# A new order of a head's attention work, and the causal mask added on VectorE

## What was changed

The mask product is taken out of `score`. The constant mask becomes 128 x 512 (384 columns of zeros, then the triangle), and one VectorE operation adds it to a tile's scores in PSUM and gives each row's maximum. The steps of TensorE, VectorE and ScalarE are written in a new order; `queries` is split in two, `query_rope` in three, and the reciprocal is split off `normalize`. The block of zeros that is stored into the experts' input is 64 columns wide instead of 128.

```diff
-                nc.tensor.matmul(ps[:, S0 + i, i * P:(i + 1) * P], t["ident_b"][:, :], t["mask"][:, :], start=False,
-                                 stop=False, skip_group_check=True)
...
-                nc.vector.reduce_max(mx[:, par, i:i + 1], ps[:, S0 + i, 0:(i + 1) * P], AX.X).then_inc(mx_ready, 1)
+                scores = ps[:, S0 + i, 0:(i + 1) * P]
+                nc.vector.tensor_tensor_reduce(scores, scores, t["mask"][:, (TT - 1 - i) * P:], 1.0, MASKED, ALU.add,
+                                               ALU.max, mx[:, par, i:i + 1]).then_inc(mx_ready, 1)
...
-        zeros = sb("zeros", [P, P])
+        zeros = sb("zeros", [P, HZ])
...
+                             zeros[:, :].unsqueeze(1).to_broadcast([P, XS_SLOTS // B * (H // HZ), HZ])).then_inc(blank_stored, 16)
```

TensorE's step, without the step that projects a group out (before, then after):

```diff
-                for i in range(0 if out else TT):
-                    if i == TT - 1 and not last:
-                        queries(b, k + 1, (j + 1) % 2)
-                    if not first:
-                        turn_probs(b, k - 1, (j - 1) % 2, i, after_out=(j == 1 and i == 0))
-                    if not tail:
-                        score(b, k, j % 2, i, first)
...
+                if not last:
+                    rope_query(b, k + 1, new)
+                if not tail:
+                    score(b, k, cur, 0, first)
...
+                    if not first:
+                        turn_probs(b, k - 1, old, 0)
+                    if not tail:
+                        score(b, k, cur, 1, first)
+                    if not first:
+                        turn_probs(b, k - 1, old, 1)
+                    if not tail:
+                        score(b, k, cur, 2, first)
+                    if not first:
+                        turn_probs(b, k - 1, old, 2)
+                        turn_probs(b, k - 1, old, 3)
+                    if not last:
+                        content_query(b, k + 1, new)
+                    if not tail:
+                        score(b, k, cur, 3, first)
                 if not first:
                     context(b, k - 1)
```

VectorE's step (after; before, each tile's `probs_low`, `maxima` and the `normalize` of the tile ahead followed each other, with `query_rope` ahead of the last tile and the context's low part at the end):

```diff
+                    if not first:
+                        probs_low(b, k - 1, 0)
+                    if not tail:
+                        maxima(b, k, cur, 0)
+                        maxima(b, k, cur, 1)
+                    if not first:
+                        probs_low(b, k - 1, 1)
+                    if not tail:
+                        invert(b, k, cur, 0)
+                        normalize(b, k, cur, 0)
+                    if not last:
+                        rope_full(b, k + 1)
+                    if not first:
+                        probs_low(b, k - 1, 2)
+                    if not last:
+                        rope_high(b, k + 1, new)
+                    if not first:
+                        probs_low(b, k - 1, 3)
+                    if not tail:
+                        maxima(b, k, cur, 2)
+                        maxima(b, k, cur, 3)
+                        invert(b, k, cur, 1)
+                        normalize(b, k, cur, 1)
+                        invert(b, k, cur, 2)
+                    if not last:
+                        query_low(b, k + 1, new)
+                    if not tail:
+                        normalize(b, k, cur, 2)
+                        invert(b, k, cur, 3)
+                    if not first:
+                        context_low(b, k, j)
+                    if not tail:
+                        normalize(b, k, cur, 3)
```

More of the change, by code:

```diff
@@ L54 @@
 NBUF = 3
+HZ = P // 2
 WIDTH = [max(256, (i + 1) * P) for i in range(TT)]
@@ L92, in setup_block @@
         mod_rows = sb("mod_rows", [B, 4, H])
-        mask_f = sb("mask_f", [P, P])
+        mask_f = sb("mask_f", [P, L])
         rw_row = sb("rw_row", [RW, H])
@@ L350, in _ @@
             nc.vector.tensor_copy(t["mask"][:, :], mask_f[:, :])
-            nc.vector.tensor_copy(t["ident_b"][:, :], t["ident"][:, :])
             dve.wait_ge(c_T_mm, 1)
@@ L537, in batch @@
                     x_loaded, 16)
-                sp.dma_start(d["xs"][bass.ds(b * (XS_SLOTS // B * P), XS_SLOTS // B * P)].rearrange("(p s) (c n) -> p (s c) n", p=P, n=P),
-                             zeros[:, :].unsqueeze(1).to_broadcast([P, XS_SLOTS // B * KC, P])).then_inc(blank_stored, 16)
+                sp.dma_start(d["xs"][bass.ds(b * (XS_SLOTS // B * P), XS_SLOTS // B * P)].rearrange("(p s) (c n) -> p (s c) n", p=P, n=HZ),
+                             zeros[:, :].unsqueeze(1).to_broadcast([P, XS_SLOTS // B * (H // HZ), HZ])).then_inc(blank_stored, 16)
                 with sp.Fori(1, NH // 2) as pair:
@@ L661, in step @@
             def step(b, k, j, first=False, last=False, tail=False, ending=False, out=False):
+                cur, new = j % 2, (j + 1) % 2
                 if out:
[L663 to L670, removed]
-                for i in range(0 if out else TT):
-                    if i == TT - 1 and not last:
-                        query_high(b, k + 1, (j + 1) % 2)
+                    exps(b, k, cur, 0)
+                    exps(b, k, cur, 1)
+                    for i in range(TT):
+                        probs_high(b, k - 1, i)
+                    exps(b, k, cur, 2)
+                    query_high(b, k + 1, new)
+                    exps(b, k, cur, 3)
+                else:
                     if not first:
-                        probs_high(b, k - 1, i)
+                        probs_high(b, k - 1, 0)
+                        probs_high(b, k - 1, 1)
                     if not tail:
-                        exps(b, k, j % 2, i)
+                        exps(b, k, cur, 0)
+                        exps(b, k, cur, 1)
+                    if not first:
+                        probs_high(b, k - 1, 2)
+                        probs_high(b, k - 1, 3)
+                    if not last:
+                        query_high(b, k + 1, new)
+                    if not tail:
+                        exps(b, k, cur, 2)
+                        exps(b, k, cur, 3)
                 if not first:
@@ L715, in turn, with query, rope_query, content_query @@
                         ins.then_inc(normed_T, 1)
[L717 to L728, removed]
+            def query(b, k, par, bank, slot, mm, free):
+                after(pe, free, at_head(b, k))
+                three(nc, ps[:, bank, :], head_w[:, par, slot, :], head_w[:, par, slot + 1, :], q0_hi[:, :],
+                      q0_lo[:, :], True, False)
+                nc.tensor.matmul(ps[:, bank, :], head_w[:, par, slot + 2, :], q1_hi2[:, :], start=False,
+                                 stop=False)
+                nc.tensor.matmul(ps[:, bank, :], head_w[:, par, slot + 2, :], q1_lo[:, :], start=False,
+                                 stop=True).then_inc(mm, 1)
+            def rope_query(b, k, par):
+                pe.wait_ge(head_loaded[par], at_head(b, k) * 8 + (16 - 8 * par))
+                query(b, k, par, QRP, 3, qr_mm, qr_full_ready)
+            def content_query(b, k, par):
+                query(b, k, par, QC, 0, qc_mm, qc_lo_ready)
             def score(b, k, par, i, first):
@@ L751, in turn_probs @@
                     after(pe, ctx_lo_ready, n)
-                if after_out:
-                    after(pe, gated_ready, n)
+                if after_out and i < 2:
+                    after(pe, gated_ready, n - 1 + i)
                 for c in range(i + 1):
@@ L790, in step @@
             def step(b, k, j, first=False, last=False, tail=False, ending=False, out=False):
+                old, cur, new = (j - 1) % 2, j % 2, (j + 1) % 2
+                if not last:
+                    rope_query(b, k + 1, new)
+                if not tail:
+                    score(b, k, cur, 0, first)
                 if out:
-                    score(b, k, j % 2, 0, first)
-                    score(b, k, j % 2, 1, first)
+                    score(b, k, cur, 1, first)
                     project_out(b, k - 1)
-                    score(b, k, j % 2, 2, first)
-                    turn_probs(b, k - 1, (j - 1) % 2, 0, after_out=True)
-                    turn_probs(b, k - 1, (j - 1) % 2, 1)
-                    queries(b, k + 1, (j + 1) % 2)
[L799 to L804, removed]
+                    turn_probs(b, k - 1, old, 0, after_out=True)
+                    score(b, k, cur, 2, first)
+                    turn_probs(b, k - 1, old, 1, after_out=True)
+                    turn_probs(b, k - 1, old, 2)
+                    content_query(b, k + 1, new)
+                    turn_probs(b, k - 1, old, 3)
+                    score(b, k, cur, 3, first)
+                else:
                     if not first:
-                        turn_probs(b, k - 1, (j - 1) % 2, i, after_out=(j == 1 and i == 0))
+                        turn_probs(b, k - 1, old, 0)
                     if not tail:
-                        score(b, k, j % 2, i, first)
+                        score(b, k, cur, 1, first)
+                    if not first:
+                        turn_probs(b, k - 1, old, 1)
```

(78 more changed lines are left out.)

## What the kernel has to compute

```python
q_latent = x @ wq_down
q_content = (q_latent @ wq_up).reshape(b, l, NH, HD)        # NH 16, HD 128
q_rope = apply_rope((q_latent @ wq_rope).reshape(b, l, NH, RD))   # RD 64
kv_latent = x @ wkv_down
k_content = (kv_latent @ wk_up).reshape(b, l, NH, HD)
v = (kv_latent @ wv_up).reshape(b, l, NH, HD)
k_rope = apply_rope(x @ wk_rope)                            # shared by the heads
...
scores = jnp.einsum('bqhd,bkhd->bhqk', q, k) * scale
scores = jnp.where(causal_mask[None, None], -jnp.inf, scores)
attn = jax.nn.softmax(scores, axis=-1)
out = jnp.einsum('bhqk,bkhd->bqhd', attn, v).reshape(b, l, NH * HD)
return out @ wo
```

## The kernel as it stood

| what | value |
|---|---|
| profiled execution, its own time | 2289.07 us |
| span of its profile | 2287.2 us |
| TensorE products busy | 1951.1 us, 85% |
| VectorE busy | 1147.5 us, 50% |
| ScalarE busy | 607.2 us, 27% |
| GpSimd busy | 693.7 us, 30% |
| mean granted TensorE clock, 300 to 700 us | 0.90 |
| TensorE products busy, 300 to 700 us | 335.83 of 400 us |
| VectorE busy, 300 to 700 us | 237.38 of 400 us |

### Profiler output for the unedited kernel

One profiled execution on the slowest core, in us unless ns is written; L12 is line 12 of the kernel. 1 busy time (PEld: TensorE's weight loads), 2 busy tenths in 40 slices (PEclk: granted clock), 3 DMA queues, 4 the chain that ended last, 5 costly groups with the idle time before them and its releaser, 6 DMA issues. The chain is left out here.

```text
span 2287.2 us, 33429 instructions
## 1 busy us (share of the span) xinstructions
PE 1951.1 (85%) x10164; PEld 1633.4 (71%) x10165; DVE 1147.5 (50%) x2620; ACT 607.2 (27%) x1444; POOL 693.7 (30%) x685
## 2 busy tenths in 40 slices
PE   6679996799968999689985999999799999999910
PEld 4357775677756777577774788888699999999900
DVE  3646665466655666456664654443422222222247
ACT  1223332333323333133331111111122322322300
POOL 1231122111131111312113125540544555550066
PEclk8889997899979999699996999999899999999955
DMA  8540012511034001431013414420444444422277
GB/s 264 194 127 28 28 39 79 155 31 32 33 105 135 29 28 39 138 96 35 28 35 135 186 56 147 152 101 5 152 155 154 151 159 154 148 83 73 76 233 238
DMA packets 128661, 242.37 MB, mean 106 GB/s; under 512 B 12377, under 2 KB 55385, under 8 KB 125870
## 3 DMA queue, kind: packets, MB, share of 16 engines
q1 hardware_dynamic: 106568, 163.40, 21.6%
q0 software_dynamic: 13296, 68.17, 8.4%
q10 hardware_dynamic: 8698, 9.51, 1.4%
HBM read 155.29 MB, written 85.75 MB: 105 GB/s over the span
## 5 line engine op out<-in xcount | busy, mean ns | idle before, releaser
L657 ACT ACTIVATE probs<-ps_attn,nmx 128x128 f32<-128x128 f32 (+3 forms) x256 | 135.3, 528 | 462.2 <-DVE nmx L930 460.9
L592 POOL TENSOR_TENSOR qr_lo<-qr_full,qr_hi 128x512 fp32r<-128x512 f32 x64 | 82.3, 1286 | 485.4 <-DVE qr_hi L915 485.4
L64 PE MATMUL ps_routed<-wt_hi,h_tile_hi 128*128 x632 | 211.8, 335 | 10.5 <-DVE h_tile_lo L1723 4.9
L66 PE MATMUL ps_routed<-wt_hi,h_tile_lo 128*128 x632 | 204.7, 324 | 0.0
L65 PE MATMUL ps_routed<-wt_lo,h_tile_hi 128*128 x632 | 204.6, 324 | 0.0
L906 DVE TENSOR_TENSOR pt_lo<-ps_attn,pt_hi 128x128 fp32r<-128x128 f32 (+3 forms) x256 | 123.4, 487 | 84.0 <-ACT pt_hi L651 83.9
L608 POOL TENSOR_TENSOR xt<-xt,gated 128x512 f32<-128x512 f32 x64 | 82.3, 1286 | 262.7 <-DVE gated L989 262.7
L1629 POOL TENSOR_TENSOR wt_lo<-raw,wt_hi 128x704 fp32r<-128x704 f32 (+1 forms) x105 | 156.4, 1521 | 0.0
L1730 DVE TENSOR_TENSOR act<-silu,ps_routed 128x352 f32<-128x352 f32 x79 | 41.3, 522 | 221.7 <-PE ps_routed L66 221.7
L64 PE MATMUL ps_shared<-h_hi,gu_hi 128*128 128x512 f32 x352 | 137.9, 392 | 11.6 <-POOL gu_lo L1206 11.6
L755 PE MATMUL ps_attn<-ident,probs 128*128 128x128 f32 x640 | 109.9, 277 | 43.0 <-DVE ctx_lo L906 38.6
(11 more groups left out here) (255 smaller groups left out, 5218.0 us busy)
## 6 DMA issues: line engine op xcount, KB each, us to landing
raw<-in_w_exp POOLq DMA_DIRECT2D x14, 2176.0 KB, 9.3
head_w_in<-scratch_head_w SPq DMA_DIRECT2D x64, 384.0 KB, 3.0
scratch_xs<-zeros SPq DMA_DIRECT2D x4, 5120.0 KB, 24.3
rows_in<-scratch_xs SPq DMA_DIRECT2D x80, 256.0 KB, 2.6
scratch_y<-y SPq DMA_DIRECT2D x79, 256.0 KB, 2.0
wmod<-in_wmod ACTq DMA_DIRECT2D x6, 1024.0 KB, 7.9
scratch_head_w<-head_w SPq DMA_DIRECT2D x16, 384.0 KB, 2.6
xn<-in_x SPq DMA_DIRECT2D x5, 1024.0 KB, 6.2
```

Source lines behind the costliest of these rows:

```text
L64: nc.tensor.matmul(out, w_hi, x_hi, start=start, stop=False)
L66: return nc.tensor.matmul(out, w_lo, x_hi, start=False, stop=stop)
L592: nc.gpsimd.tensor_tensor(qr_lo[:, par, :], qr_full[:, :], r32(qr_hi[:, par, :]), ALU.subtract).then_inc(qr_lo_ready, 1)
L657: nc.scalar.activation(probs[:, par, i, 0:(i + 1) * P], ps[:, S0 + i, 0:(i + 1) * P], ACT.Exp, bias=nmx[:, par, i:i + 1], scale=SCALE, acc ...
```

## On the chip

Faster: a run takes 3.7% less time than it did.

| what | before | after |
|---|---|---|
| time, median | 2289.38 us | 2205.85 us (2201.92 to 2206.40) |
| profiled execution, its own time | 2289.07 us | 2206.40 us |
| span of its profile | 2287.2 us | 2204.4 us |

The ratio is 0.9632, with a 95% interval of 0.9615 to 0.9648: 83.5 us less. Here are, for the kernel after, TensorE's groups that answer to the earlier trace rows, 110 to 1050 us (busy, mean ns | idle before, releasers). The line of the mask product is gone.

A forecast was written before the change was run, and what follows sets the result against it. The prediction took TensorE, which attention's heads queue for, as the bound, its own work filling most of each head's 12 us. It summed 31 + 43 - 12 - 5 = 57 us saved, giving 2233 us, range 2190 to 2295.

The forecast's parts named there:

- the mask product: In attention's score tiles on TensorE: removing 256 mask products at 0.12 us each saves 31 us, all on the path.
- the order: TensorE's attention waits ahead of transposes and first context product, about 64 us in all: two thirds gone, 43 us saved.
- the fused maximum: On VectorE in attention, four per head, an estimated 0.1 us more each: 25 us, half of it charged, 12 us.
- the store of zeros: The blanking store of 24.3 us, in pieces half as long, ahead of the third head's weights: charged 5 us.
- The rival for slower: In attention, VectorE becomes the limit, each head some 0.6 us longer, ending near 2330 us; slower overall had 0.18.

## Review

### Why the prediction was right, and which of its terms were wrong

It said 2233 us (2190 to 2295), faster, as the sum of four terms: 31 us from the mask product, 43 from the order, less 12 for the fused maximum and 5 for the store of zeros. Measured were 2205.85 us, 83.5 us less than before. Taken one after another, the runs give 72.6 us for the order, 34.7 for the mask product in the new order, less 24.1 for the fused maximum, 83.2 us in all. These three add up by construction, as each is the distance from one run to the next, and taken another way they would have other sizes. Against these the order was short by 29.6 us and the mask product by 3.7, the fused maximum was charged 12.1 too little and the store 5 too much. The errors partly cancel, and the wide range held what was left; that the total came within 26 us is in part luck.

**The main cause is the new order.** With the mask left on TensorE, the order alone took the kernel from 2289.0 to 2216.4 us (72.6 us); moving the mask to VectorE as well brought the other 10.6 us. The place of the gain was named rightly. TensorE's recorded wait ahead of the transposes fell from 36.7 to 18.7 us and ahead of the context from 22.1 to 4.6 us, and in a plain step of the kernel after, 9.46 us instead of 10.88, neither place waits.

**The order's term was mis-sized: 43 us, measured 72.6.** It took two thirds of 64 us of recorded idle time. In the plain steps that were read both waits went wholly, and a recorded wait is shorter than what it costs: the tail of the product ahead is counted as busy, and the first product behind the wait takes longer (0.34 us to the next one instead of 0.23). In one step, waits recorded as 0.56 and 0.17 us cost 0.70 and 0.45 us by the products' start times, 1.15 us together; the order alone shortened the plain step from 10.88 to 9.69 us, by 1.19. Forty such steps make 48 us. The remaining 25 us lie in the other steps and at the changes of sequence (86.0 us before, 83.1 with the order alone), which the prediction did not treat apart.

**The mask product's size was right, its place was not.** The prediction had its 31 us "all on the path", with TensorE as the engine that the heads queue for, and added them to the order's gain. With the product deleted in the old order, and nothing put in its place, the kernel took 2288.0 us against 2289.4. The two waits of a step grew by 0.49 us, just what TensorE saved, and the step kept its length, because the chain through VectorE and ScalarE set it. In the new order the same deletion was worth 34.7 us (2216.4 to 2181.8): 0.49 us in each plain step, 20 us in forty of them, and 11 us at the three changes of sequence. The terms of the sum were not independent: the order made TensorE the limit of the plain step, and only then did TensorE's work cost time.

**The fused maximum was charged at half its VectorE time, 12 us, and cost 24.1 us** in the new order: 2181.8 us with the plain maximum and no mask, 2205.85 with the fused one. From the start of a 512-column maximum to the start of the next operation it is 0.72 us before (440.08 to 440.80) and 0.79 us after (448.24 to 449.03), so there the estimate of 0.1 us for each was near. But two of these operations in a row stand ahead of the low part that tile 3's transposes wait for. They start that low part 0.34 us later, 0.17 us for each, and in the step read, seven transposes take 0.95 us instead of 0.69. The plain step is 9.46 us with the fused maximum and 9.20 without it, which makes about 11 us in forty steps. Another 10 us came at the three changes from one of the four sequences to the next, 82.7 us instead of 79.5 each. There, after equal waits of 2.5 us, TensorE's granted clock was 0.50 for the next 3.4 us with the fused maximum and 1.00 without it; this is about 1.4 us of each 3.2 (the first 384-column product starts 4.21 us after the wait instead of 2.78). Why the clock fell in the one kernel and not in the other stays open. So half was too little to charge, but a charge in full, 25 us, would have met the 24.1 by luck. In the old order, where the mask came off TensorE for nothing, the fused maximum made the kernel 9.4 us slower than before (2298.4 us).

**No cost of the store of zeros shows.** Charged with 5 us, it landed in 27.4 us instead of 24.3, and no TensorE wait in attention was ended by a DMA. No run put the wide block back alone, so this is argued from the waits.

**The rival for slower, a fused maximum of twice the old time, did not come:** its record is 497 ns against 484 for the plain maximum, plus a reading of 141 ns that overlaps with it. What can turn this change slower is another thing, lists that do not fit each other. With VectorE's and ScalarE's plain steps in the old order and TensorE's in the new, the kernel took 2397.6 us; with TensorE's alone in the old order, 2260.4 us. With the mask on VectorE and every list old, it took 2298.4. So VectorE's and ScalarE's lists bring 38 us without TensorE's, and TensorE's without theirs costs 99, each together with the new order of the steps that project. Which single move inside them is worth most was not tried.

### What to carry to other kernels

Where the busiest engine waits once or twice in every turn of a loop, the loop can be set by the chain that it waits for, as it was here. Work taken from that engine then only lengthens the wait (2288.0 us against 2289.4 here), so give it other work to do at the wait first, and count a saving of work only after that. Write the lists of all engines together: TensorE's list moved without the others made the kernel 108.6 us slower than before here (2397.6 us against 2289.0), more than the whole change gained. To size a wait, take the distance between the starts of the instructions around it, not the recorded idle time, and look into rows that join several instructions.

### What the runs showed of the hardware

- With TensorE's list alone in the new order, TensorE ran at half speed after a wait of 2.34 us: granted clock 0.55 over the next 3.5 us, 256-column products 0.21 us apart instead of 0.12. In the kernel before, a wait of 1.01 us left the clock at 1.00. The length of the wait does not settle it: after 2.50 us the clock was 0.50 for 3.4 us in the kernel after, and after 2.49 us at the same place it was 1.00 in the same kernel without the mask. The two levels are 1.2 and 2.4 GHz in the Trainium skill, "TensorE: Matmul & The Clock Gate", Part 1. By what that Part says of back-to-back products, 256 columns are an estimated 0.21 and 0.11 us apart at them; the measured 0.21 and 0.12 us agree. A wait can so cost more than its own length.
- The fused add and maximum leaves two records, the operation (497 ns in the mean) and a reading of the accumulator (141 ns), yet behind 512 columns the next operation starts only 0.07 us later than behind a plain maximum (0.79 us instead of 0.72). Two in a row moved what follows them by 0.34 us. That an operation which writes out its accumulator is two instructions stands in the Trainium skill, "VectorE: DVE Perf Modes", "Two Vector instructions with no wait between them"; the trace agrees.
- Cutting the 5120 KB store from pieces of 512 B to 256 B made it land in 27.4 us instead of 24.3. It took 27.0 to 27.6 us in all six kernels with the narrow block, and 24.2 and 24.3 in the two with the wide one, whatever the order. The Trainium skill, "DMA: Bandwidth & Descriptors", Specifications, has line rate from 512 B up; the trace agrees in direction, by 13%.
